# Gated layers of a three-pass float32 kernel: a first block of one plain tile pair, and token sums taken from kept float32 tokens

## What was changed

Layer M is cut into blocks of 2, 4, 4 and 4 tiles (before 4, 3, 3, 4), F into 2, 2, 3 and 4 (before 4, 3, 4). Only the first two tiles of a gated layer are plain now; tiles 2 and 3 become seven-product units. ScalarE copies each turned token tile a second time, in float32, into `x_half0` and `x_half1` (`keep`), and TensorE waits for that copy (`x_kept`) before it turns into the bank again. `x_sums` makes the four token sums from these copies, one half of the tokens at a time, with one subtraction each; ScalarE's high parts wait for all of them. Remainders 1 and 2 are made before the pair's last product, 4 and 3 in the down phase. GpSimd's weight sums and splits move accordingly, and the low part of the attention's mixed weights (`mix_rest`) moves from the first block of M to the second.

```diff
@@ -100,8 +100,8 @@
-    blocks = [Block("M", 0, 4, False), Block("M", 4, 3, False), Block("M", 7, 3, False), Block("M", 10, 4, True),
-              Block("F", 0, 4, False), Block("F", 4, 3, False), Block("F", 7, 4, True),
+    blocks = [Block("M", 0, 2, False), Block("M", 2, 4, False), Block("M", 6, 4, False), Block("M", 10, 4, True),
+              Block("F", 0, 2, False), Block("F", 2, 2, False), Block("F", 4, 3, False), Block("F", 7, 4, True),
               Block("A", 0, 0, True, attention=True),
@@ -184,13 +184,13 @@
-    return layer in "MF" and tile >= 4
+    return layer in "MF" and tile >= 2
...
     slot = tile % 2
-    return tile // 2 - 2 if layer == "M" else 5 + tile // 2 - 2
+    return tile // 2 - 1 if layer == "M" else 6 + tile // 2 - 1
@@ -315,15 +315,15 @@
     wd_lo, e_t = place("wd_lo", [MAXT, D], F32R, at=e)
-    xs_hi, xs_lo, part, rest = ([None] * 3 for _ in range(4))
+    xs_hi, xs_lo, part = ([None] * 3 for _ in range(3))
     e = e_t
...
         xs_lo[i], e = place(f"xs_lo{i}", [2, HALF], F32R, at=e)
-        rest[i], _ = place(f"rest{i}", [2, HALF], at=e)
+    x_half = [place("x_half0", [KD, HALF], at=mix_at + KD * D * 4)[0], place("x_half1", [KD, HALF], at=e)[0]]
+    for i in range(3):
         xs_hi[i], e = place(f"xs_hi{i}", [2, HALF], F32R, at=e)
-    part4, _ = place("part4", [KD, T], at=xT_lo_at)
-    rest4, _ = place("rest4", [KD, T], at=xT_hi_at)
+    part.append(place("part3", [2, HALF], at=e - 2 * HALF * 4)[0])
     up_odd = [None, None]
@@ -701,17 +701,11 @@
                 for p in range(b.straight // 2 if b.gated else 0):
-                    if p == 0 and b.pending is not None and b.pending.layer == "SSD":
-                        mix_rest()
-                    if p == 1:
-                        prepare(b.layer, 4)
-                        prepare(b.layer, 5)
-                        for i in range(2):
-                            split_lo(b, i)
-                    for s in range(2):
-                        following = heir(b.layer, b.first + 2 * p + s)
-                        if following is not None and not sevens(*following):
-                            rest_of(*following)
+                    wait(pool, "xn_done", b.norm0)
+                    prepare(b.layer, 2)
+                    prepare(b.layer, 3)
+                    for i in range(2):
+                        split_lo(b, i)
                 if b.seven:
@@ -724,14 +718,17 @@
                         rest_of(*own)
+                        if b.layer == "M" and b.first == 2:
+                            mix_rest()
                         prepare(*heir(b.layer, b.units[-1].tile + 1))
                 elif not b.attention:
+                    if b.opening:
+                        rest_of(b.layer, 2)
                     for i in range(2, 4) if b.opening else ():
...
                     if b.opening:
-                        rest_of(b.layer, 4)
-                        rest_of(b.layer, 5)
-                        prepare(b.layer, 6)
+                        rest_of(b.layer, 3)
+                        prepare(b.layer, 4)
@@ -773,6 +770,11 @@
                 copy(xT_hi[:, :, tok(tile)], bank[bk][:, :].rearrange("p (k n) -> p k n", k=KD), "xT_hi_done")
+
+            def keep(j, tile, bk):
+
+                act.wait_ge(S["xT_lo_done"], j + 1)
+                copy(x_half[tile // 4][:, :, tok(tile % 4)], bank[bk][:, :].rearrange("p (k n) -> p k n", k=KD), "x_kept")
@@ -964,6 +966,8 @@
                 y_top(c)
+                if c >= 4:
+                    keep(c - 4, c - 4, 7)
@@ -1022,13 +1026,16 @@
-                wait(act, f"xs_sum{i}", 1 + (b.layer == "F"))
+                wait(act, "xs_sum4", 2 * (1 + (b.layer == "F")))
                 if i == 4:
-                    copy(halves(xT_hi, 0, 1), halves(part4, 0, 1), "xs_hi_done4")
+                    wait(act, "up_mm", b.group1)
+                    copy(halves(xT_hi, 0, 1), quarters(part[3][:, :, :]), "xs_hi_done4")
                 else:
+                    if i == 3:
+                        wait(act, "xs_lo_done4", 1 + (b.layer == "F"))
                     copy(xs_hi[i - 1][:, :, :], part[i - 1][:, :, :], f"xs_hi_done{i}")
-            def pair(b, p, following, pending=None, last_pair=False):
+            def pair(b, p, pending):
@@ -1036,6 +1043,8 @@
                         evac_hi(i, i, 6 + i % 2)
+                    for i in (NT - 4, NT - 3):
+                        keep(i, i, 6 + i % 2)
                 elif pending is not None:
@@ -1044,27 +1053,22 @@
                         evac_hi(b.norm0 - 2 + u, NT - 2 + u, (6 if ssd else 4) + u)
+                    for tile in range(NT - 2 if ssd else NT - 4, NT):
+                        keep(b.norm0 - NT + tile, tile, (4 if tile >= NT - 2 and not ssd else 6) + tile % 2)
                 hi_down(b, p)
...
                     copy(a_hi[:, :, :], mix[:, :, :], "mixhl_hi")
-                if b.opening and p == 1:
-                    for i in range(1, 4):
-                        sum_hi(b, i)
                 last = g + 2
                 activate(b, last, 0)
-                if last_pair:
-                    for i in range(2):
-                        split_hi(b, i)
-                if following[0] is not None:
-                    act.wait_ge(S["up_mm"], last + 1)
-                    hi_up(*following[0])
-                    hi_sums(*following[0])
+                for i in range(2):
+                    split_hi(b, i)
+                sum_hi(b, 1)
+                act.wait_ge(S["up_mm"], last + 1)
+                hi_up(b.layer, 2)
+                hi_sums(b.layer, 2)
+                sum_hi(b, 2)
                 activate(b, last + 1, 1)
-                if following[1] is not None:
-                    wait(act, "up_mm", last + 2)
-                    hi_up(*following[1])
-                    hi_sums(*following[1])
@@ -1150,9 +1154,7 @@
                 for p in range(b.straight // 2 if b.gated else 0):
-                    heirs = [heir(b.layer, b.first + 2 * p + s) for s in range(2)]
-                    pair(b, p, [n if not sevens(*n) else None for n in heirs],
-                         pending if p == 0 else None, last_pair=p == b.straight // 2 - 1)
+                    pair(b, p, pending)
                 if b.moe:
@@ -1168,6 +1170,8 @@
                             evac_hi(b.norm0 + tile, tile, 6 + tile % 2)
+                            for kept in (tile - 1, tile) if b.layer == "M" and tile % 2 else ():
+                                keep(b.norm0 + kept, kept, 6 + kept % 2)
                         if b.layer == "F":
@@ -1176,6 +1180,9 @@
                     sum_hi(b, 4)
+                    hi_up(b.layer, 3)
+                    hi_sums(b.layer, 3)
+                    sum_hi(b, 3)
                 if b.moe:
@@ -1194,10 +1201,6 @@
                         evac_hi(b.norm0 + tile, tile, 6 + tile % 2)
-                if b.opening:
-                    for tile in (4, 5):
-                        hi_up(b.layer, tile)
-                        hi_sums(b.layer, tile)
@@ -1581,61 +1584,40 @@
-            def x_sums(b):
-
-                one, two, other = quarters(part[0][:, :, :]), quarters(part[1][:, :, :]), quarters(rest[0][:, :, :])
-                dve.wait_ge(S["xT_lo_done"], b.norm0)
-                dve.tensor_tensor(one, f32(halves(xT_hi, 0, 1)), f32(halves(xT_hi, 0, 0)), ALU.subtract)
-                link(dve.tensor_tensor(other, f32(halves(xT_lo, 0, 1)), f32(halves(xT_lo, 0, 0)), ALU.subtract))
-                dve.tensor_tensor(one, one, other, ALU.add).then_inc(S["xs_sum1"], 1)
-                wait(dve, "xs_sum1", 1 + (b.layer == "F"))
-                link(dve.tensor_tensor(two, f32(halves(xT_hi, 1, 1)), one, ALU.subtract))
-                dve.tensor_tensor(two, two, f32(halves(xT_lo, 1, 1)), ALU.add).then_inc(S["xs_sum2"], 1)
-
-            def x_third(b):
-
-                three, other = quarters(part[2][:, :, :]), quarters(rest[2][:, :, :])
-                dve.tensor_tensor(three, f32(halves(xT_hi, 1, 1)), f32(halves(xT_hi, 0, 1)), ALU.subtract)
-                link(dve.tensor_tensor(other, f32(halves(xT_lo, 1, 1)), f32(halves(xT_lo, 0, 1)), ALU.subtract))
-                dve.tensor_tensor(three, three, other, ALU.add).then_inc(S["xs_sum3"], 1)
-
-            def x_fourth(b):
-
-                wait(dve, "up_mm", b.group1)
-                wait(dve, "xs_sum3", 1 + (b.layer == "F"))
-                four, other = halves(part4, 0, 1), halves(rest4, 0, 1)
-                wait(dve, "xs_lo_done2", 1 + (b.layer == "F"))
-                dve.tensor_tensor(four, f32(halves(xT_hi, 1, 0)), quarters(f32(xs_hi[1][:, :, :])), ALU.subtract)
-                link(dve.tensor_tensor(other, f32(halves(xT_lo, 1, 0)), quarters(f32(xs_lo[1][:, :, :])), ALU.subtract))
-                dve.tensor_tensor(four, four, other, ALU.add).then_inc(S["xs_sum4"], 1)
+            def x_sums(b, half):
+
+                wait(dve, "x_kept", b.norm0 - (0 if half else NT // 2))
```

(50 more changed lines are left out.)

## What the kernel has to compute

```python
def _L0_attn_ref(hidden_states, w_in, ..., gate_w, up_w, down_w):
    h = res + mamba2(rmsnorm(hidden_states, ln1_w), ...)
    res = h
    h2 = rmsnorm(h, ln2_w)
    mlp = silu(h2 @ gate_w.T) * (h2 @ up_w.T) @ down_w.T        # M: 512 -> 1792 -> 512
    return res + mlp
...
def _L0_ffn_ref(x, W_gate, W_up, W_down):                       # F: 512 -> 1376 -> 512
    up = jnp.einsum('td,fd->tf', xf, W_up)
    gate = jax.nn.silu(jnp.einsum('td,fd->tf', xf, W_gate))
    y = jnp.einsum('tf,df->td', gate * up, W_down)
```

## The kernel as it stood

| | before |
|---|---|
| median of 3 runs | 715.18 us |
| profiled execution | 714.86 us, span 713.1 us |
| PE (TensorE) busy | 691.9 us, 97% |
| PEld (weight load) busy | 559.2 us, 78% |
| DVE (VectorE) busy | 433.1 us, 61% |
| ACT (ScalarE) busy | 313.5 us, 44% |
| POOL (GpSimd) busy | 331.8 us, 47% |
| mean granted TensorE clock | 0.994 |

### Profiler output for the unedited kernel

The page is one execution under the profiler, slowest core; times in us unless marked ns, Lnnn a source line. Parts: engine busy times, 40 slices in busy tenths (PEclk is TensorE's granted clock), DMA queues, the critical chain, the costliest instruction groups (busy, mean ns, idle before and its releaser), DMA issues.

```text
span 713.1 us, 8599 instructions
## 1 busy us (share of the span) xinstructions
PE 691.9 (97%) x3122; PEld 559.2 (78%) x3122; DVE 433.1 (61%) x796; ACT 313.5 (44%) x520; POOL 331.8 (47%) x271
## 2 busy tenths in 40 slices
PE   5999999999999999999999999999999999999993
PEld 4778867778888888888888878888888887888882
DVE  6689847996795433434465498343446774353666
ACT  4366486744333533524535243351544446532022
POOL 1110289844887474783540496567444104625000
PEclk9999999999999999999999999999999999999997
DMA  8998001000101111201200201120121001210012
GB/s 310 376 244 208 1 27 63 1 1 30 60 30 59 45 59 43 92 30 60 88 30 1 71 23 43 57 89 30 29 70 63 30 1 31 84 35 1 0 41 78
DMA packets 17177, 46.99 MB, mean 66 GB/s; under 512 B 2288, under 2 KB 2544, under 8 KB 16112
## 3 DMA queue, kind: packets, MB, share of 16 engines
q1 hardware_dynamic: 16272, 40.16, 16.5%
q0 software_dynamic: 864, 6.29, 4.2%
HBM read 44.35 MB, written 2.10 MB: 65 GB/s over the span
## 4 chain that ended last, share of the span: by engine, by line
PE 88%; DVE 8%; issue 2%; ACT 1%; DMA 0%; POOL 0%; ACTq 0%; SPq 0%; DVEq 0%
PE bank L1805 27%; PE bank L1807 27%; PE bank L1806 27%; PE bank L1827 2%; DVE wd_lo L1560 1%; DVE rest L1589 1%; PE bank L1914 1%; DVE xs_lo L1619 1%; PE bank L1940 1%; PE bank L1938 1%; DVE hT L1551 1%; PE bank L1863 1%; PE bank L1856 1%; PE bank L1855 1%; DMA raw<-in_w_in 0%
## 5 line engine op out<-in xcount | busy, mean ns | idle before, releaser
L1805 PE MATMUL bank<-xT_hi,up_hi 128*128 128x512 f32 x390 | 155.0, 397 | 8.7 <-DVE xT_lo L1301 7.9
L1807 PE MATMUL bank<-xT_hi,up_lo 128*128 128x512 f32 x390 | 152.9, 392 | 0.0
L1806 PE MATMUL bank<-xT_lo,up_hi 128*128 128x512 f32 x390 | 152.6, 391 | 0.0
L542 POOL TENSOR_TENSOR up_lo<-raw,up_hi 128x1024 fp32r<-128x1024 f32 (+1 forms) x35 | 75.4, 2161 | 137.9 <-ACT up_hi L740 137.9
L1805 PEld LDWEIGHTS bank<-xT_hi,up_hi 128*128 128x128 f32 x390 | 73.7, 189 | 26.3 <-DVE up_lo L1294 7.9
L1806 PEld LDWEIGHTS bank<-xT_lo,up_hi 128*128 128x128 f32 x390 | 73.7, 189 | 15.9 <-issue 0.5
L1807 PEld LDWEIGHTS bank<-xT_hi,up_lo 128*128 128x128 f32 x390 | 73.6, 189 | 15.9
L654 POOL TENSOR_TENSOR h_lo<-hT,h_hi 128x1024 fp32r<-128x1024 f32 (+3 forms) x38 | 67.5, 1805 | 26.1 <-ACT h_hi L740 26.1
L1805 PE MATMUL bank<-wd_hi,h_hi 128*128 128x512 f32 x200 | 78.4, 392 | 0.1
L1807 PE MATMUL bank<-wd_hi,h_lo 128*128 128x512 f32 x200 | 78.1, 390 | 0.0
L1806 PE MATMUL bank<-wd_lo,h_hi 128*128 128x512 f32 x200 | 77.9, 390 | 0.0
(11 more groups left out here) (255 smaller groups left out, 1488.0 us busy)
## 6 DMA issues: line engine op xcount, KB each, us to landing
raw<-in_up_M SPq DMA_DIRECT2D x14, 512.0 KB, 3.4
wps<-in_wp POOLq DMA_DIRECT2D x6, 1024.0 KB, 12.0
raw<-in_up_F SPq DMA_DIRECT2D x11, 512.0 KB, 3.3
raw<-in_down_M SPq DMA_DIRECT2D x6, 512.0 KB, 3.6
raw<-in_w_in SPq DMA_DIRECT2D x5, 512.0 KB, 8.0
raw<-in_down_F SPq DMA_DIRECT2D x5, 512.0 KB, 3.6
raw<-in_up_E SPq DMA_DIRECT2D x10, 256.0 KB, 2.6
x_f<-in_xT SPq DMA_DIRECT2D x4, 512.0 KB, 7.8
```

The costliest lines, as they stand in the source:

```text
L542: pool.tensor_tensor(dst, src, hi.bitcast(F32), ALU.subtract).then_inc(S[f"w_lo{slot}"], 1)
L1805: pe.matmul(out, s_hi, m_hi, start=first, stop=False, skip_group_check=onto)
L1806: pe.matmul(out, s_hi, m_lo, start=False, stop=False, skip_group_check=onto)
L1807: return pe.matmul(out, s_lo, m_hi, start=False, stop=last, skip_group_check=onto)
```

## Measured

The edit cost 0.73% of the run time.

| | before | after |
|---|---|---|
| median | 715.12 us (13 runs) | 720.74 us (13 runs, 719.62 to 723.58) |
| ratio to before | | 1.0073, 95% interval 1.0058 to 1.0087 |
| profiled execution | 714.86 us, span 713.1 us | 720.28 us, span 718.6 us |
| mean granted TensorE clock | 0.994 | 0.990 |

A forecast was written before the change was run, and what follows sets the result against it. TensorE was taken to bound the kernel, busy 100.00 of 100 us in F. From 715.2 us, less 5.5 for matmuls saved, plus 6.6 for stalls and 0.7 for F's two-tile block, came 717.0 us, range 710.5 to 720.5.

The forecast's parts named there:

- The saving: Tiles 2 and 3 of M and F as seven-product units: 24 matmuls fewer at 0.228 us, 5.5 us off TensorE.
- The direction and the place: Slower (0.39; faster 0.36, same 0.25), by a stall at the fifth output tile, waiting for the pair's last hT product.
- The stall's size: Before the fifth output tile of the opening down phase: 3.3 us per layer, 6.6 us in M and F.
- The count behind it: Differences 3.5, copies 4.2, remainder 1.8, product 0.7, then split: about 12.4 us, starting 3.6 us before the pair ends.
- The block of two tiles: In F, less early work to cover the block's last split: 0.7 us more.
- The other side: GpSimd quiet during VectorE's sums, stalls about 1 us in all, 710.7 us; faster as a whole had chance 0.36.

## Looking back

### Why the kernel became slower, and what the prediction missed

**The cause.** The change takes 24 matmuls at 0.228 us off TensorE, 5.5 us, and more than gives them back in the openings of the two gated layers. There the four token sums, their remainders and the first units' weights now share one plain pair and a down phase of 10.9 us (48 matmuls at 0.228 us) with the last hT product, its split and the additions. In these traces VectorE, ScalarE and GpSimd did their operations in the order of the program, and the urgent work stood behind work that could wait: on VectorE the pair's last hT product came behind two remainders and ended 6.7 us after the pair's matmuls in M, 5.0 us in F; on GpSimd the split of it came behind 5.3 us of weight parts of a later tile. TensorE stood still for 3.42 us in M and 1.76 us in F before the fifth output tile, and 1.19 us before F's first unit. With nothing but the order of these operations changed on VectorE, ScalarE and GpSimd, the kernel took 715.05 us instead of 720.74, as fast as before the change (ratio 0.9987, interval 0.9973 to 1.0001). With VectorE's and ScalarE's order alone it took 727.19, with GpSimd's alone (the splits of hT before the weight parts of the later tile) 717.18: the holds are two, side by side, and lifting one leaves the other. In the profiled execution the waits of 3.42, 1.76, 1.19 and 0.72 us and 3.2 us at half clock (below), less the 5.5 us saved, make 4.8 of the 5.4 us lost. The rest lies within what the restart behind a wait costs besides, an estimate of 0.3 us for each: from 187.32 to 191.46 us, around the 3.42 us, two matmul starts took 4.14 us, and two at full clock take 0.46.

**The saving was right.** 24 matmuls fewer at 0.228 us was the forecast; 24 fewer ran, and the cost of one stayed (437 in 100 us of F, 438 before).

**The direction and the place were right.** The forecast was slower, by a stall before the fifth output tile of each opening down phase, with the last hT product late behind sums and remainders. The trace shows that wait in both layers. The direction was hardly preferred, with a chance of 0.39 for slower and 0.36 for faster. The forecast of 717.0 us was too low: 720.74 lies just above its range, 710.5 to 720.5, and set on the 715.18 us from which it started, the ratio 1.0073 makes 720.4, just inside.

**The stall's size was right in M by luck, and too large in F.** Predicted 3.3 us in each; the waits were 3.42 and 1.76 us. The count behind it had errors that cancelled in M. It started from the third hT product, put 3.6 us before the end of the pair's matmuls; in M that product ended 2.1 us before it (179.94 against 182.1 us), behind the first half of the differences. The second half of the differences then took 0.68 us each, not 0.88, with GpSimd idle beside them, and ScalarE's four copies 3.7 us, not 4.2. And the split's place on GpSimd, behind up_lo and ux_lo (2.50 and 2.76 us), was left out of the sum; it cost some 0.4 us in M, as ScalarE's copy was there near 189.4 us and the split began at 189.84. In F the third product ended 4.3 us before the pair's matmuls did, and the wait was the shorter for it.

**What was left out: the clock.** After the 3.42 us of standing still the granted clock was 0.66 on average over the next 5 us, 0.50 from 192 to 194 us, and nine matmul intervals cost 1.6 us more. In E, behind sixteen thin products, another stretch at half clock cost 1.6 us; the profile before has none there. These 3.2 us of the profiled execution are most of the distance between 717.0 and 720.74; the prediction's sum had no term for the clock. The loss is not the same in every execution: three of the 13 showed a mean clock of 0.994, as before the change, and still took 719.62 us, so that most of the 5.6 us is not the clock's. The Trainium skill, page "TensorE: Matmul & The Clock Gate", Part 1, says that the slow clock is the resting state and that activity lifts it; the trace agrees in M, where 0.50 followed an idle stretch. Why E's stretch was slow in one kernel and not in the other stays open. It was slow again with the last product and its split both moved ahead (0.82 and 0.84 from 630 to 640 us), and at full clock in the kernel before and with GpSimd's order alone, though the work of E is the same in all three changed kernels.

**What was left out: a second wait in F.** Before F's first unit TensorE lost 1.19 us. The trace names no releaser, but the addition that this unit's banks wait for, the seventh of eight, ends just before, behind a remainder of 2.88 us. VectorE in F:

```profile
415.82 2.88 DVE L1607 TENSOR_TENSOR xs_lo<-part,xs_hi 128x1024 fp32r<-128x1024 f32 x1
418.62 1.87 DVE L1679 TENSOR_TENSOR xres<-xres,bank 128x512 f32<-128x512 f32 x3
```

These three additions are the sixth to the eighth, the last begins at 419.8 us, and the unit began at 419.99. With GpSimd's order changed, the like wait in M is put down to an addition by name. That it is the same in F was not shown by a run of its own.

**The block of two tiles was right.** Predicted 0.7 us more, for a last split with less work before it to cover it; the wait for that split is 0.72 us. The prediction had the place for a reason, the size without a working.

**The other side did not come.** The prediction's strongest rival was 710.7 us, with stalls of about 1 us in all; it needed a quiet GpSimd while VectorE makes the sums. For the first half of the tokens GpSimd was at work, and the differences took 1.12 to 1.77 us against 0.68 alone; a remainder took 1.23 us alone and up to 2.88 beside GpSimd. The Trainium skill, page "SBUF — State Buffer", section "SBUF: two separate sides", says that a VectorE operation with two SBUF inputs and a GpSimd operation that reads SBUF contend for one pair of ports, and that the one that comes second waits for the other's whole instruction. The trace agrees in direction: where two such operations overlap, one of them at least is longer (GpSimd's two splits in M took 1.26 and 2.27 us, the second beside a remainder of VectorE that took 1.23 as it does alone). Whether it is a whole instruction each time these rows do not show.

**A theory that fell.** The first reading after the result held that freeing the last product and its split would end the stall. With both moved ahead the kernel took 724.26 us: the wait went over to the additions, which free the four output banks and now stood behind the first two remainders, 3.8 us late in each layer. Only with the remainders spread between the additions did it go.

### What to carry to other kernels

When work is moved into a shorter stretch, list for each engine what the bounding engine will ask for next, and put that first; whatever is needed only by a later unit goes between. For a wait with several holds the profile names one, so before trusting the releaser look when each of the others came, and what comes second. With only the last product and its activation moved ahead, the 6.0 us of wait were put down to additions, while the split that TensorE needed ended 0.05 us before it went on. And lifting either hold alone left the kernel at 717 to 728 us. Price a single long wait of TensorE above its length, since the matmuls behind it may run at half clock.

### What was not expected of the hardware

A wait of 3.42 us in one piece was followed by matmuls at 0.426 us instead of 0.228, whereas about the same waiting in two pieces (2.41 and 0.98 us, with GpSimd's order changed) left the clock at 1.00; waits of 3.8 to 6.0 us in other orders were followed by half clock too. So an order that hardly shortened the waits in M gained 3.6 us in all: 1.3 us are shorter waits in F, 1.6 us the half clock in M, and a like stretch in E was gone as well, which no run ties to the order.
